# Cross-attention on one core: softmax weights change layout on VectorE and the DMA queues instead of TensorE

### What does this kernel compute?

```python
def _L0_xattn_ref(q, k, v, W_qs, W_ks, W_vs, fc_w, fc_b, ln_g, ln_b):
    ...
    qh = (q @ W_qs).reshape(B, Lq, N_HEAD, K_DIM)
    kh = (k @ W_ks).reshape(B, k.shape[1], N_HEAD, K_DIM)
    vh = (v @ W_vs).reshape(B, v.shape[1], N_HEAD, V_DIM)
    attn = jnp.einsum('bqhd,bkhd->bhqk', qh, kh) / temperature
    attn = jax.nn.softmax(attn, axis=-1)
    out = jnp.einsum('bhqk,bkhd->bqhd', attn, vh).reshape(B, Lq, N_HEAD * V_DIM)
    out = out @ fc_w + fc_b
    x = out + residual
    mu = jnp.mean(x, axis=-1, keepdims=True)
    var = jnp.mean(jnp.square(x - mu), axis=-1, keepdims=True)
    return (x - mu) * jax.lax.rsqrt(var + LN_EPS) * ln_g + ln_b
```

### What was edited?

The softmax weights are no longer transposed by TensorE. VectorE transposes 32x32 squares of a tile from one SBUF buffer to another (`turned`). When a group is complete, 16 transfers on SyncE's queue move its squares to their places in `wt_lo`, 32 partitions to 32 partitions. ScalarE makes the high half from there for a whole group in three pieces, and GpSimd subtracts it in place to leave the low half. The keys are 12 blocks of 128 (the last one partly zero) instead of 12 slots of 120 or 121. The four groups of tiles become six, of 3, 2, 2, 2, 2 and 2 tiles; in the last one the second tile has 64 rows, and its squares are moved in runs of one block's rows. A tile's scores are one set of three PSUM banks, of which there are two; the maximum is one instruction for a tile and the exponential two instead of three. The products of a group come several steps later than before: groups 3, 4 and 5 are multiplied in the next batch's steps 0 to 5.

```diff
-GROUPS = [range(0, 3), range(3, 6), range(6, 9), range(9, 13)]
+GROUPS = [range(0, 3), range(3, 5), range(5, 7), range(7, 9), range(9, 11), range(11, 13)]
+PIECES = 3
+PRODUCTS = {0: (3, 0, 6), 1: (3, 6, 12), 2: (4, 0, 6), 3: (4, 6, 12), 4: (5, 0, 6), 5: (5, 6, 12),
+            6: (0, 0, 4), 7: (0, 4, 8), 8: (0, 8, 12), 9: (1, 0, 6), 10: (1, 6, 12), 11: (2, 0, 6), 12: (2, 6, 12)}
+SPLITS = {1: 4, 3: 5, 5: 0, 8: 1, 10: 2, 12: 3}
+ATTENDS = {0: 2, 2: 3, 4: 4, 6: 5, 9: 0, 11: 1}
...
+        def turned_view(g):
+            n = BLOCKS * QUADS * SQ * tiles(g)
+            return turned[g % 2][:, 0:n].rearrange("p (k c r) -> p k c r", k=QUADS, c=BLOCKS)
+        def by_quadrant(buffer, g):
+            return buffer[:, 0:BLOCKS * group_rows(g)].rearrange("p (q c r) -> p q c r", q=QUADS, c=BLOCKS)
+        def by_block(buffer, g):
+            return buffer[:, 0:BLOCKS * group_rows(g)].rearrange("p (c r) -> p c r", c=BLOCKS)
+        def piece_of(buffer, g, piece):
+            part = slice(PIECE * piece, PIECE * piece + PIECE)
+            if even(g):
+                return by_quadrant(buffer, g)[:, :, part, :]
+            return by_block(buffer, g)[:, part, :]
...
+            def spread_reciprocals(b, g, first):
+                n = tiles(g)
+                stored_count = sp.to_reg(b * (16 * NG) + 16 * (g + 1))
+                if not (first and g < 2):
+                    sp.wait_ge(attended_done, b * NG + (g - 1))
+                sp.wait_ge(recip_stored, stored_count)
+                sp.dma_start(recip_rows[g % 2][:, 0:P * n], recip_line[g:g + 1, 0:P * n].broadcast_to([P, P * n]))\
+                  .then_inc(rows_spread[g % 2], 16)
+            def move_squares(b, g, first):
+                turned_count = sp.to_reg(n_tile(b, GROUPS[g].stop - 1))
...
+                sp.wait_ge(squares_turned, turned_count)
+                source = turned_view(g)
+                for k in range(QUADS):
+                    for q in range(QUADS):
+                        width = SQ * quad_tiles(g, q)
+                        if even(g):
+                            target = by_quadrant(wt_lo[g % 3], g)[SQ * k:SQ * k + SQ, q, :, :]
+                        else:
+                            at = quad_start(g, q)
+                            target = by_block(wt_lo[g % 3], g)[SQ * k:SQ * k + SQ, :, at:at + width]
+                        sp.dma_start(target.bitcast(F32), source[SQ * q:SQ * q + SQ, k, :, 0:width])\
+                          .then_inc(moved[g % 3], 16)
+            def body(b, par, first, last):
                 for g in range(NG):
+                    store_reciprocals(b, g)
+                    move_squares(b, g, first)
                     spread_reciprocals(b, g, first)
...
+            def low_half(b, g, piece):
+                pool.wait_ge(wt_hi_done, n_piece(b, g, piece))
+                low = piece_of(wt_lo[g % 3], g, piece)
+                pool.tensor_tensor(low, low.bitcast(F32), piece_of(wt_hi[g % 2], g, piece).bitcast(F32),
+                                   ALU.subtract).then_inc(wt_lo_done, 1)
...
-                for i in range(CS):
-                    at = START[c] + n * i
-                    r = rows(t) if i else P
-                    done = pe.transpose(dst[0:n, i, 0:r], weights[0:r, t % 2, at:at + n], ident[0:r, 0:r])
...
+            def product(g, c, dst):
+                if even(g):
+                    o = dst[:, 0:group_rows(g)].rearrange("p (q r) -> p q r", q=QUADS)
+                    hi, lo = by_quadrant(wt_hi[g % 2], g)[:, :, c, :], by_quadrant(wt_lo[g % 3], g)[:, :, c, :]
+                else:
+                    o = dst[:, 0:group_rows(g)]
+                    hi, lo = by_block(wt_hi[g % 2], g)[:, c, :], by_block(wt_lo[g % 3], g)[:, c, :]
+                pe.matmul(o, ctx_hi[:, c, :], hi, start=(c == 0), stop=False)
+                pe.matmul(o, ctx_lo[:, c, :], hi, start=False, stop=False)
+                done = pe.matmul(o, ctx_hi[:, c, :], lo, start=False, stop=(c == BLOCKS - 1))
...
+            def exponentials(src, b, t, par):
+                p = (par + t) % 2
+                act.activation(weights[:, p, 0:2 * CW].rearrange("p (c k) -> p c k", c=2), src[:, 0:2, 0:CW], ACT.Exp,
+                               bias=neg_max[:, t:t + 1], accum_out=row_sum[:, t, 0:1]).then_inc(exp_done, 1)
+                act.activation(weights[:, p, 2 * CW:K], src[:, 2, 0:K - 2 * CW], ACT.Exp,
+                               bias=neg_max[:, t:t + 1], accum_out=row_sum[:, t, 1:2]).then_inc(exp_done, 1)
+            def high_half(b, g, first):
+                act.wait_ge(moved[g % 3], n_moved(b, g))
...
+                for piece in range(PIECES):
+                    act.activation(piece_of(wt_hi[g % 2], g, piece), piece_of(wt_lo[g % 3], g, piece).bitcast(F32),
+                                   ACT.Copy).then_inc(wt_hi_done, 1)
...
+            def maximum(src, b, t):
+                dve.wait_ge(scores_ready, n_tile(b, t))
+                dve.tensor_reduce(neg_max[:, t:t + 1], src[:, :, 0:CW], AX.XY, ALU.max, negate=True)\
                    .then_inc(max_ready, 1)
+            def turn_squares(b, t, par, first):
+                g = group_of(t)
+                r = rows(t)
+                at = SQ * (t - GROUPS[g].start)
+                dve.wait_ge(exp_done, n_exp(b, t))
...
+                source = weights[0:r, (par + t) % 2, :].rearrange("p (c k j) -> p c k j", k=QUADS, j=SQ)
+                target = turned_view(g)[0:r, :, :, at:at + SQ].rearrange("p k c i -> p c k i")
+                dve.transpose(target, source).then_inc(squares_turned, 1)
```

More of the change, by code:

```diff
@@ L26 @@
 P = 128
+SQ = 32
+QUADS = P // SQ
 HEADS = 16
-WARM_UP = 6
 KD = 64
@@ L62, in cross_attention @@
     WHALF = HEADS * KD // 2
[L63 to L72, removed]
+    BLOCKS = -(-K // P)
+    FULL = K // P
+    REST = K - P * FULL
+    KP = BLOCKS * P
+    QB = QG * Q
@@ L74, in rows, with tiles, quad_tiles @@
+    TWICE = CHUNKS * CW - K
+    PIECE = BLOCKS // PIECES
+    BANK = 512
+    assert D == P and V == P and Q <= P and BLOCKS % PIECES == 0 and CW <= BANK
+    assert GROUPS[-1].stop == TILES and B % 2 == 0 and TILES % 2 == 1 and REST + TWICE <= P
+    CTX_PIECE = [min(BANK, CHUNKS * CW - BANK * n) for n in range(PIECES)]
     def rows(t):
         return min(P, ROWS - P * t)
+    def tiles(g):
+        return len(GROUPS[g])
+    def quad_tiles(g, q):
+        return sum(rows(t) > SQ * q for t in GROUPS[g])
@@ L77, in group_of, with even, group_rows, quad_start @@
+    def even(g):
+        return all(quad_tiles(g, q) == tiles(g) for q in range(QUADS))
+    def group_rows(g):
+        return sum(rows(t) for t in GROUPS[g])
+    def quad_start(g, q):
+        return SQ * sum(quad_tiles(g, p) for p in range(q))
     def group_of(t):
         return next(g for g in range(NG) if t in GROUPS[g])
-    def group_rows(g):
-        return sum(rows(t) for t in GROUPS[g])
[L83 to L87, removed]
@@ L119, in cross_attention @@
[L119 to L133, removed]
@@ L134, in cross_attention, with before @@
[L134 to L143, removed]
+    def before(t, g):
+        return t < GROUPS[g].stop
+    first_order = dict(EARLY)
@@ L145, in filled, with mine @@
+    for t in range(max(LATE) + 1):
+        first_order.update(LATE[t])
+    plain = [e for e in first_order if e[0] not in ("q", "ctxT", "s")]
     def filled(e):
         return plain.index(e) + 1
+    def mine(e):
+        return [f for f in plain if (f in BY_ACT) == (e in BY_ACT)].index(e) + 1
     with ExitStack() as stack:
@@ L192, in cross_attention @@
         rstd = sb("rstd", [Q, B])
[L194 to L199, removed]
+        W = HEADS * KD
@@ new lines, in cross_attention @@
+        w_in, wk_in = turned[1][:, 0:W], turned[1][:, W:2 * W]
+        wkT = turned[1][:, 2 * W:3 * W].rearrange("p (n d) -> p n d", n=PAIRS)
+        fc_in = attended[:, 0:W].rearrange("p (n d) -> p n d", n=PAIRS)
+        x_in = M[0:Q, HEADS // 2:HEADS, :]
+        zeros = M[:, 0, :]
+        recip_line = nc.dram_tensor("recip_line", [NG, RW], F32, kind="Internal").ap()
+        sets = [stack.enter_context(nc.psum_tensor(f"scores{i}", [P, CHUNKS, BANK], F32)) for i in range(2)]
+        pv = stack.enter_context(nc.psum_tensor("pv", [P, BANK], F32))
@@ L223, in cross_attention @@
+        scores_ready, max_ready, exp_done = sem("scores_ready"), sem("max_ready"), sem("exp_done")
+        squares_turned = sem("squares_turned")
+        moved = [sem(f"moved{i}") for i in range(3)]
+        wt_hi_done, wt_lo_done, pv_done = sem("wt_hi_done"), sem("wt_lo_done"), sem("pv_done")
+        total_ready, recip_ready, recip_stored = sem("total_ready"), sem("recip_ready"), sem("recip_stored")
+        rows_spread = [sem(f"rows_spread{i}") for i in range(2)]
         attended_done = sem("attended_done")
@@ L231, in cross_attention @@
         result_ready, stored = sem("result_ready"), sem("stored")
+        QBLOCKS = HEADS // QG
         def batches(eng, body):
```

(275 more changed lines are left out.)

523 lines of the change are left out of this document (152 added, 371 removed).

### What does the profiler show before the change?

The page is one execution under the profiler, slowest core; times in us unless marked ns, Lnnn a source line. Parts: engine busy times, 40 slices in busy tenths (PEclk is TensorE's granted clock), DMA queues, the critical chain, the costliest instruction groups (busy, mean ns, idle before and its releaser), DMA issues.

```text
span 658.4 us, 12258 instructions
## 1 busy us (share of the span) xinstructions
PE 645.8 (98%) x4052; PEld 588.6 (89%) x4052; DVE 468.5 (71%) x948; ACT 417.1 (63%) x1019; POOL 58.9 (9%) x58
## 2 busy tenths in 40 slices
PE   5999999999999999999999999999999999999997
PEld 4889988999889998899989998899988999889986
DVE  1677787768775877667877678676877587775773
ACT  1666676657765776656766567665776577665671
POOL 3200002200021000400012000220002100040000
PEclk9999999999999999999999999999999999999999
DMA  7201010211002110021001001020100101000101
GB/s 175 78 2 14 12 12 17 51 21 14 1 16 57 12 12 16 0 57 12 12 16 43 14 12 12 16 51 18 12 0 16 57 12 12 16 3 12 14 13 41
DMA packets 14053, 16.14 MB, mean 25 GB/s; under 512 B 5404, under 2 KB 11400, under 8 KB 14032
## 3 DMA queue, kind: packets, MB, share of 16 engines
q1 hardware_dynamic: 13607, 14.59, 11.1%
q10 hardware_dynamic: 425, 1.26, 0.8%
HBM read 15.39 MB, written 0.46 MB: 24 GB/s over the span
## 4 chain that ended last, share of the span: by engine, by line
PE 96%; DMA 2%; ACT 1%; DVE 0%; issue 0%; SPq 0%; DVEq 0%
PE tbank L501 21%; PE pv L562 11%; PE ring L398 11%; PE pv L563 10%; PE pv L564 10%; PE ring L400 10%; PE ring L399 10%; PE ring L410 4%; PE ring L570 4%; DMA x_in<-in_x_dram 2%; PE ring L405 2%; PE ring L426 1%; ACT weights L598 0%; PE ring L564 0%; PE ring L562 0%; PE ring L563 0%
## 5 line engine op out<-in xcount | busy, mean ns | idle before, releaser
L656 ACT ACTIVATE wt_hi<-tbank 120x512 fp32r<-120x512 f32 (+3 forms) x312 | 181.5, 582 | 207.4 <-PE tbank L501 206.3
L686 DVE TENSOR_REDUCE mx<-ring 128x1 f32<-128x480 f32 (+1 forms) x309 | 193.9, 653 | 98.4 <-PE ring L400 98.1
L793 DVE TENSOR_TENSOR wt_lo<-tbank,wt_hi 120x512 fp32r<-120x512 f32 (+3 forms) x312 | 203.4, 664 | 40.1 <-ACT wt_hi L656 38.7
L598 ACT ACTIVATE weights<-ring,neg_max 128x480 f32<-128x480 f32 (+1 forms) x309 | 200.4, 659 | 1.0 <-DVE neg_max L690 1.0
L501 PEld LDWEIGHTS tbank<-ident,weights 128*120 128x120 f32 (+1 forms) x1248 | 158.6, 152 | 38.1 <-issue 7.7
L501 PE MATMUL tbank<-ident,weights 128*120 128x128 f32 (+1 forms) x1248 | 187.8, 271 | 0.4 <-ACT weights L598 0.2
L562 PE MATMUL pv<-wt_hi,ctx_hi 121*128 121x384 f32 (+3 forms) x372 | 137.4, 369 | 0.0
L398 PE MATMUL ring<-ctxT_hi,q_hi 128*128 (+2 forms) x309 | 135.7, 439 | 0.0
L563 PE MATMUL pv<-wt_hi,ctx_lo 121*128 121x384 f32 (+3 forms) x372 | 128.3, 345 | 0.0
L564 PE MATMUL pv<-wt_lo,ctx_hi 121*128 121x384 f32 (+3 forms) x372 | 128.2, 345 | 0.0
L400 PE MATMUL ring<-ctxT_hi,q_lo 128*128 (+2 forms) x309 | 117.9, 382 | 0.0
(11 more groups left out here) (95 smaller groups left out, 339.8 us busy)
## 6 DMA issues: line engine op xcount, KB each, us to landing
ctx_in<-in_ctx_dram SPq DMA_DIRECT2D x7, 720.0 KB
recip_rows<-recip_line SPq DMA_DIRECT2D x24, 192.0 KB, 3.8
recip_rows<-recip_line SPq DMA_DIRECT2D x8, 256.0 KB, 3.6
ctx_in<-in_ctx_dram ACTq DMA_DIRECT2D x1, 720.0 KB
wk_in<-in_L_xattn_W_ks_dram ACTq DMA_DIRECT2D x2, 256.0 KB, 6.9
w_in<-in_L_xattn_W_qs_dram SPq DMA_DIRECT2D x2, 256.0 KB, 7.9
fc_in<-in_L_xattn_fc_w_dram SPq DMA_DIRECT2D x1, 512.0 KB, 12.2
w_in<-in_L_xattn_W_vs_dram SPq DMA_DIRECT2D x1, 512.0 KB, 3.8
```

The lines of the kernel that those rows point to most:

```text
L598: act.activation(weights[:, t % 2, START[c]:START[c] + WIDTH[c]], src[:, 0:WIDTH[c]], ACT.Exp, bias=neg_max[:, t:t + 1], accum_out=row_sum ...
L656: act.activation(wt_hi[g % 2][0:n, CS * c:CS * c + CS, at:at + r], tbank[k % TBANKS][0:n, :, 0:r], ACT.Copy).then_inc(wt_hi_done, 1)
L686: dve.tensor_reduce(mx[:, t, c:c + 1], src[:, 0:WIDTH[c]], AX.X, ALU.max).then_inc(chunk_max, 1)
L793: dve.tensor_tensor(wt_lo[g % 2][0:n, CS * c:CS * c + CS, at:at + r], tbank[k % TBANKS][0:n, :, 0:r], hi.bitcast(F32), ALU.subtract)\
```

### How long did it take before?

| | us |
|---|---|
| median of three runs | 660.73 (659.53 to 660.76) |
| profiled execution, span | 658.4 |
| TensorE matmul (PE) busy | 645.8 (98%) |
| VectorE (DVE) busy | 468.5 (71%) |
| ScalarE (ACT) busy | 417.1 (63%) |
| GpSimd (POOL) busy | 58.9 (9%) |

### Did it help?

New time over old: 1.0124, so slower.

The changed kernel takes 667.95 us (median of four, 665.92 to 673.06); the kernel before, beside it, 660.75 us (659.53 to 660.86). The ratio is 1.0124, with a 95% interval of 1.0085 to 1.0163: it is slower by 1.2%, where faster was forecast. The difference is clear of the noise, but under 2%, which counts as the same here.

The account below looks back on a forecast made before the run. TensorE bounded the kernel before; after the change it needed about 523 us, with the other engines and the queue close. Eight batches of 69 us (552), 20 for the start and 40 for the tail gave 612 us, range 560 to 700.

Parts of the forecast that it names:

- the 138 us of transposes: TensorE's transposes of the weights into `tbank`: 21% of the chain of waits, 138 us, removed by the change.
- 15 us come back for smaller matmuls: TensorE's context products: 1728 matmuls of about 267 columns instead of 1152 of 400, adding 15 us.
- 523 us remain: TensorE's total need after the change: 646 - 138 + 15 = 523 us.
- 55, 52 and 60 us a batch: Work per batch: GpSimd's subtraction and context split 55, ScalarE's exponentials and high halves 52, VectorE with its transposes about 60.
- 61 to 72 us a batch: Transfer queue's busy time: 38 us for 9.8 MB, plus 23 to 34 us for the last group's small pieces.
- 60 to 90 ns: Estimated time of each small piece in the last group's transfers, 384 on each of 16 engines.
- 69 us a batch: Period of one batch in the changed kernel, taken as 69 us, 552 us for eight.
- 60 us for start and end: Time outside the eight batches: 20 us for the start, 40 us for a longer tail.
- The way to slower: Transfers into 32 partitions at half rate bind: 106 us a batch, 82 with overlap, 716 us; chance of slower 0.27.
- 257 GB/s for full DMA engines: Full transfer rate, taken from a stretch that moved 139 GB/s at a share of 0.54.

### Why was the prediction wrong?

The prediction gave 612 us, faster; the changed kernel took 667.95 us, 1.2% slower than the 660.75 us before. That lies inside the stated range of 560 to 700 us, but by its width and not by its reasons. The main cause is a cost that the prediction's sum did not have: the time that SyncE needs to issue a transfer. One issue of a move between SBUF strips of 32 partitions took 0.63 us from start to start (16 in 10.04 us at best), whether it carried 32, 96, 144 or 192 KB. There are 96 in a batch, in order on one queue. In one steady period of 78.2 us they held 65.9 us, and the queue's other loads, stores and spreads 7.3 us. So the bound passed from TensorE straight to SyncE's queue: TensorE's busy time fell by 81 us, from 645.8 to 564.4, but a batch only from 78.2 to 75.8 us.

Three runs show it. With a third of the bytes in the same number of transfers the time was 659.48 us, almost as slow. With half as many transfers of twice the size in five of the six groups, the same bytes, it was 616.81 us. With all work kept and a quarter of the transfers issued by ScalarE instead of SyncE it was 594.13 us, a tenth faster than before the change.

**TensorE: the 138 us of transposes go, 15 us come back for smaller matmuls, 523 us remain.** Right in kind. With a quarter of the issues on ScalarE, TensorE was busy for 537 us, 3% more. In the changed kernel itself it was 564 us, and the mean granted clock was 0.93 where it had been 1.00 before: TensorE now stood waiting again and again. With the issues on two queues the clock was 0.98. The lower clock goes with the waits; nothing was run that changes it alone, and no run measures the 15 us by themselves.

**GpSimd, ScalarE and VectorE stay below TensorE: 55, 52 and 60 us a batch.** About right as busy time: GpSimd's 412 us make 52 a batch, ScalarE's 364 make 45, VectorE's 435 make 54. Their places in the chain were not foreseen: once the issues were spread over two queues, GpSimd led the chain with 47%, ahead of TensorE with 10%.

**Transfers: 61 to 72 us a batch of the DMA engines' time, by bytes and packets.** This is the step that failed, and it failed in its kind, not only in its size. What it counted came out lower than forecast: the queue of the transfers, with the context loads in it, held the DMA engines for 61.1% of 666.2 us, 51 us a batch. (The rows it took its packets from give 86 ns each, not 89; its 60 to 90 ns stand either way.) With less than half the bytes the time fell by only 1.3%. The prediction counted the bytes and the packets of a transfer and left out its issue, though the trace before already showed 0.32 us for an issue of SyncE, the spread of the reciprocals; 96 of even these are 31 us a batch on one queue. At the 0.63 us that this kind took they are 60 us. The slower ones among them and the queue's other work make it 73, of a period that was forecast at 69.

**69 us a batch, and 60 us for start and end.** The loads of the next batch's context come once a batch. These rows show them: the register step ahead of each in the kernel before, then the loads of the changed kernel and of the one with a quarter of the issues on ScalarE (ns min/median/max, first and last start us):

```profile
L307 SPq FUSED_REGOPS  x6: 51/51/52, 123.0 to 514.0; - x6
```

```profile
L267 SPq DMA_DIRECT2D ctx_in<-in_ctx_dram x7: 389/399/1333, 64.1 to 519.0; - x7
```

```profile
L267 SPq DMA_DIRECT2D ctx_in<-in_ctx_dram x7: 390/400/415, 63.4 to 467.6; - x7
```

That is 78.2 us a batch before (five periods), 75.8 after and 67.4 with two issuing queues (six periods each). Eight batches of 75.8 leave 60 us of the span of 666.2. Start and end were right together, and the period was 7 us short, some 54 us in eight batches. In the kernel before, the same sum leaves 33 us for start and end of the span of 658.4: a batch did become 2.4 us shorter, and the longer start and end make the whole a little slower.

**The way to slower: transfers into 32 partitions reach half the rate, 716 us.** Its direction came true, its mechanism did not, so the direction was luck. The prediction took 257 GB/s for full DMA engines, from a stretch of the kernel before. From 280 to 360 us of the changed kernel they moved 160 GB/s at a share of 0.71, which is 225 GB/s when full and not half of 257. And a third of the bytes left the time nearly as it was.

The Trainium skill's page "DMA: Bandwidth & Descriptors", section "Issuing engines are not separate DMA queues", says that starting DMAs on several engines saves only the issuing sequencer's time, "which is usually small relative to the DMA itself". The first half agrees with these runs: moving a quarter of the issues to ScalarE's queue was worth 74 us and changed no bytes. The second half is no guide here: one issue of 0.63 us is a quarter of the median 2.6 us from a transfer's issue to its landing, but landings overlap, and sixteen issues on one queue stand one behind the other.

What stays open: how far the kernel would go if GpSimd's low halves were shortened as well. With a quarter of the issues on ScalarE, GpSimd leads the chain, but 25% of the chain is time that the profile puts down to no wait, GpSimd was busy for only 60 of 80 us there, and no run took work from it. Why 16 issues sometimes took 11 to 14 us instead of 10 was not found either; with a third of the bytes they still took up to 12.4 us in the period read, so bytes alone are not the reason.

### What carries over to other kernels?

When work moves from an engine to the DMA queues, count the transfers that each queue has to issue, beside the bytes: the number of issues times the time of one issue is a bound of its own, like an engine's busy time. Read the time of an issue from the sequencer's rows in the trace, and take it for transfers of the same form. When that bound is near, make transfers fewer and larger, or give part of them to another engine's queue. That engine's sequencer pays the same time for an issue; here 46 of 123 us on ScalarE fell beside its own arithmetic, and it was busy with arithmetic for only 62% of the span.

### What did the runs show of the hardware?

- An issue of a transfer from 32 to 32 partitions took a median of 594 ns on SyncE and 616 ns on ScalarE, and did not grow with the bytes: from start to start 16 took 10.04 us at 32 KB each, 10.04 us at 96 KB and 10.12 us at 144 KB, and 8 took 5.07 us at 192 KB. A spread of the reciprocals took 0.32 us in the kernel before.
- ScalarE's issues overlapped its arithmetic in part: two of them ran from 345.85 us for 1.26 us beside an exponential of 1.06 us from 345.64 us, but another of 1.58 us held up the next operation for 1.57 us. Of the 123 us that 192 issues took, 46 fell beside its operations.
- VectorE turned 128x1536 float32 elements in 32x32 squares in 1.77 us, 1.15 ns an element of a partition, a little less than the 1.35 ns of its maximum before.
